# Row sums of the last unit made on TensorE from the split probabilities, with the reciprocal ahead of the copies

## What was changed

For the last unit alone (v0 = 31), each chunk of the weighing begins with two more matmuls: a 128x128 matrix of ones (rounded once, at the start, by ScalarE) times `pT_hi` and times `pT_lo`, accumulated in `ps_s`. VectorE's additions into `acc` and the two matmul groups over `acc` are left out for this unit. The reciprocal of the last unit is taken in two instructions, one of each half of the partitions, and stands before VectorE's copy of `pcT` in place of after it. The chain of the layer norm (VectorE and ScalarE) moves from the start of slot 33 to behind the scaling into `attT`.

```diff
+        ones_r = sb("ones_r", [P, 2, T], F32R)
...
+            act.activation(ones_r[:], ones[:].unsqueeze(1).to_broadcast([P, 2, T]), ACT.Copy
+                           ).then_inc(ones_ready, 1)
             split_ctxT(0, 0)
...
-                if u0 == NU + 1 and c == 0:
+                if u0 == NU + 1 and c == 7:
                     roots(2, slice(0, NT - 1))
...
+                def take_sums():
+                    dve.wait_ge(sum_ps, i * 4 + (u0 - 1))
+                    wait(dve, att_ready, i * 4 + (u0 - 2))
+                    if u0 <= NU:
+                        dve.reciprocal(rinv[:], ps_x[:, 0:4 * T]).then_inc(rinv_ready, 1)
+                    else:
+
+                        dve.reciprocal(rinv[0:T, :], ps_s[0:T, 0, 0:4 * T])
+                        dve.reciprocal(rinv[T:P, :], ps_s[T:P, 0, 4 * T:8 * T]).then_inc(rinv_ready, 1)
...
-                if c == 0 and finished(u0):
+                if c == 0 and finished(u0) and u0 <= NU:
                     accumulate(u0 - 2, NC - 1)
-                if u0 == NU + 1 and c == 0:
-                    dve.wait_ge(x1_stats_ready, NT - 1)
-                    means(range(NT - 1))
-                    inverse_roots(2, range(NT - 1))
+                if u0 == NU + 1 and c == 1:
+                    take_sums()
                 if finished(u0) and c == 2:
                     dve.wait_ge(pv_done, i * (4 * NC) + NC * (u0 - 1))
                     dve.tensor_copy(pcT[:, 1, :], ps_o[:, 1, :]).then_inc(pc1_ready, 1)
...
-                    if c >= NP_:
+                    if c >= NP_ and u0 < NU:
                         dve.wait_ge(acc_done, i * 48 + (12 * (u0 - 1) + max(c - NP_, 1)))
-                    elif finished(u0):
+                    elif c < NP_ and finished(u0):
                         dve.wait_ge(acc_done, i * 48 + (12 * (u0 - 1)))
...
-                if weighed(u0) and c >= 2:
+                if weighed(u0) and u0 < NU and c >= 2:
                     accumulate(u0 - 1, c - 1)
-                if finished(u0) and c == LAG:
-                    dve.wait_ge(sum_ps, i * 4 + (u0 - 1))
-                    wait(dve, att_ready, i * 4 + (u0 - 2))
-                    dve.reciprocal(rinv[:], ps_x[:, 0:4 * T]).then_inc(rinv_ready, 1)
+                if finished(u0) and u0 <= NU and c == LAG:
+                    take_sums()
...
+                if u0 == NU + 1 and c == 7:
+                    dve.wait_ge(x1_stats_ready, NT - 1)
+                    means(range(NT - 1))
+                    inverse_roots(2, range(NT - 1))
...
                     pe.wait_ge(lo_done, at + 1)
+                    if v0 == NU - 1:
+                        if k == 0:
+                            pe.wait_ge(ones_ready, 1)
+                            pe.wait_ge(s_ready, NC * NU)
+                        for j, p in enumerate((pT_hi, pT_lo)):
+                            last = pe.matmul(ps_s[:, 0, :], ones_r[0:w].rearrange("p e q -> p (e q)"),
+                                             p[0:w, at0 % NH_, :], start=k == 0 and j == 0,
+                                             stop=k == NC - 1 and j == 1)
+                        if k == NC - 1:
+                            last.then_inc(sum_ps, 1)
...
-                if finished(u0) and c == 1:
+                if finished(u0) and u0 <= NU and c == 1:
                     pe.wait_ge(acc_done, i * 48 + (12 * (u0 - 2) + 12))
                     for o, cols in enumerate(even_odd(acc)):
                         last = pe.matmul(ps_x[T * o:T * o + T, 0:4 * T], ones[:], cols, start=True, stop=True)
```

More of the change, by code:

```diff
@@ L120, in cross_attention @@
         sum_ps = sem("sum_ps")
+        ones_ready = sem("ones_ready")
         rinv_ready = sem("rinv_ready")
```

## The computation

```python
x = x + xattn(layernorm(x), ctx)      # x [16, 64, 256], ctx [16, 1601, 256]
# xattn, 16 heads of 64:
scores = einsum('bhld,bhrd->bhlr', q, k) * SCALE
attn   = softmax(scores, axis=-1)     # exp / row sum over the 1601 rows of ctx
out    = einsum('bhlr,bhrd->bhld', attn, v)
return out.reshape(B, L, 1024) @ Wo
x = x + attn2(layernorm(x))           # next block
x = x + experts(layernorm(x))
```

## Baseline

| | before |
|---|---|
| time, median of 3 runs (lowest to highest) | 1653.82 us (1653.75 to 1654.32) |
| the profiled execution's own time, its span | 1652.56 us, 1650.8 us |
| busy share of the span: TensorE, VectorE, ScalarE, GpSimd | 97%, 72%, 60%, 57% |
| TensorE's granted clock, mean | 0.994 |
| stretch 1360 to 1384 us: TensorE, VectorE, ScalarE, GpSimd busy | 21.75, 22.83, 15.82, 19.39 us of 24 |
| stretch 1384 to 1393 us: TensorE, VectorE, ScalarE, GpSimd busy | 5.66, 3.81, 0.60, 0.11 us of 9 |

### Profiler output for the unedited kernel

How to read it: one execution, slowest core, us unless ns; L and a number is a source line. 1 busy time by engine, 2 the same in 40 slices (tenths; PEclk the granted TensorE clock), 3 DMA queues, 4 the chain that set the end, 5 groups by cost and what they waited for, 6 DMA issues and landing times. The chain is left out here.

```text
span 1650.8 us, 27385 instructions
## 1 busy us (share of the span) xinstructions
PE 1600.6 (97%) x8976; PEld 1266.4 (77%) x8976; DVE 1193.9 (72%) x1734; ACT 990.9 (60%) x1675; POOL 947.4 (57%) x606
## 2 busy tenths in 40 slices
PE   5999999999999999999999999999999998889999
PEld 4777778777787778777877787778777775568888
DVE  3878776777777777777777777777787877676555
ACT  3666665666566656675666667665666664653332
POOL 1567565757575656666565766666666656551120
PEclk9999999999999999999999999999999999999999
DMA  5202020101011111111111111111111001101110
GB/s 189 80 11 71 11 71 11 55 25 46 28 49 33 49 33 39 42 39 44 39 43 39 43 39 42 39 43 39 43 39 42 20 1 53 49 1 58 39 38 25
DMA packets 59322, 70.13 MB, mean 42 GB/s; under 512 B 3745, under 2 KB 58289, under 8 KB 59185
## 3 DMA queue, kind: packets, MB, share of 16 engines
q1 hardware_dynamic: 59184, 68.42, 13.2%
HBM read 67.36 MB, written 1.05 MB: 41 GB/s over the span
## 5 line engine op out<-in xcount | busy, mean ns | idle before, releaser
L269 POOL TENSOR_TENSOR pT_lo<-pex,pT_hi 128x512 fp32r<-128x512 f32 (+1 forms) x416 | 598.6, 1450 | 247.9 <-ACT pT_hi L337 245.4
L331 ACT ACTIVATE sT<-ps_s 128x512 f32<-128x512 f32 (+1 forms) x416 | 247.9, 596 | 453.7 <-DVE smax L472 350.6
L435 DVE TENSOR_TENSOR acc<-acc,pex 128x512 f32<-128x512 f32 (+1 forms) x352 | 364.3, 1035 | 0.1
L553 PE MATMUL ps_s<-qk_hi,ctxT_hi 128*128 128x512 f32 (+1 forms) x832 | 340.1, 409 | 8.2 <-issue 3.0
L567 PE MATMUL ps_o<-pT_hi,ctx_hi 128*128 128x512 f32 (+1 forms) x832 | 333.5, 401 | 4.5 <-POOL pT_lo L269 3.5
L472 DVE TENSOR_TENSOR smax<-ps_s,smax 128x512 f32<-128x512 f32 (+1 forms) x352 | 241.4, 686 | 125.1 <-PE ps_s L553 122.4
L553 PE MATMUL ps_s<-qk_lo,ctxT_hi 128*128 128x512 f32 (+1 forms) x832 | 329.6, 396 | 0.0
L567 PE MATMUL ps_o<-pT_lo,ctx_hi 128*128 128x512 f32 (+1 forms) x832 | 329.4, 396 | 0.0
L553 PE MATMUL ps_s<-qk_hi,ctxT_lo 128*128 128x512 f32 (+1 forms) x832 | 328.7, 395 | 0.0
L567 PE MATMUL ps_o<-pT_hi,ctx_lo 128*128 128x512 f32 (+1 forms) x832 | 327.2, 393 | 0.0
L461 DVE TENSOR_TENSOR pex<-sT,ps_m 128x512 f32<-128x512 f32 (+1 forms) x416 | 277.6, 674 | 7.8 <-PE ps_m L592 6.5
(11 more groups left out here) (165 smaller groups left out, 1789.3 us busy)
## 6 DMA issues: line engine op xcount, KB each, us to landing
ctx_raw<-in_ctx_dram SPq DMA_DIRECT2D x64, 384.0 KB, 3.7
ctxT_raw<-in_ctxT_dram SPq DMA_DIRECT2D x48, 384.0 KB, 3.8
w_raw<-in_experts_dram SPq DMA_DIRECT2D x10, 768.0 KB, 4.7
ctxT_raw<-in_ctxT_dram SPq DMA_DIRECT2D x16, 449.0 KB, 3.5
ctx_raw<-in_ctx_dram SPq DMA_DIRECT2D x16, 65.0 KB
wq<-in_Wq_dram SPq DMA_DIRECT2D x1, 1024.0 KB, 5.5
wkT<-in_WkT_dram SPq DMA_DIRECT2D x1, 1024.0 KB, 8.1
wv<-in_Wv_dram SPq DMA_DIRECT2D x1, 1024.0 KB, 7.3
```

The lines of the kernel that those rows point to most:

```text
L269: pool.tensor_tensor(pT_lo[0:w, m0 % NH_, :], pex[0:w, m0 % NP_, :], pT_hi[0:w, m0 % NH_, :].bitcast(F32), ALU.subtract).then_inc(lo_done, 1)
L331: act.activation(sT[0:w, c, :], ps_s[0:w, BANK[c], :], ACT.Copy).then_inc(s_ready, 1)
L435: dve.tensor_tensor(acc[0:wk, :], q, p, ALU.add).then_inc(acc_done, 1)
L553: last = pe.matmul(ps_s[0:w, BANK[c], :], a[:, t, keys(c)], b[:, u0 % 2, t, u0 // 2 % 2, :], start=t == 0 and k == 0, stop=t == KT - 1 and ...
```

## Measured

Change in run time: +0.29%.

| | before | after |
|---|---|---|
| time, median (lowest to highest), 11 runs each | 1655.55 us (1653.37 to 1658.4) | 1660.26 us (1657.65 to 1663.0) |
| ratio, 95% interval | | 1.0029 (1.0019 to 1.0039) |
| profiled execution: span, mean granted clock | 1650.8 us, 0.994 | 1660.2 us, 0.988 |

A forecast was written before the change was run, and what follows sets the result against it. The prediction took the chain at the cross attention's end as the bound: TensorE paces the last unit, then two reciprocals, copy, wv product and scaling, 3.0 us later. Sum 1653.8 + 3.0 = 1656.8 us; range 1655.3 to 1658.9.

The forecast's parts named there:

- TensorE becomes the pacer of the last unit, and ends 1.5 us later: Last unit: 26 more matmuls at 0.23 us, 1.84 us per chunk of eight; last turn ends at 1386.1 instead of 1384.6.
- Two reciprocals of half the partitions cost as much as two whole ones: VectorE, last unit: each half still goes through 256 elements per partition; together 3.4 us, ending at 1388.3.
- The scaling starts 3.0 us later: End of the cross attention: after the pcT copy and wv product, scaling starts at 1390.35 us where it was 1387.37.
- The sum of 1656.8 us: Whole kernel: 1653.8 us plus 3.0 us for the later scaling, just inside 0.2%; within 0.2% had chance 0.52.
- The fall of the clock in the longer idle stretch: Ahead of the wv product: TensorE idles about 2.5 us, clock falls, some 1.7 us more, 1658.5 us; no chance of its own.
- The base of 1653.8 us: Whole kernel before the change: the starting time to which the prediction added its 3.0 us.
- The layer-norm chain costs and gives nothing: VectorE: chain moved into the 3.8 us wait for wo; it was not on the path, so no effect.
- The copy behind the reciprocals: VectorE's copy of pcT stands behind the two reciprocals and starts at 1388.3 us in place of 1384.88.

## Looking back

### Why the prediction was wrong

The main cause of the outcome: the scaling into attT, for which the whole kernel waits at the end of the cross attention, comes 3.1 us late, and TensorE, idle for 3.04 us on the way to it, falls to half its clock, so that the products with wv and wo take 1.3 to 2.7 us longer. Of the 3.1 us, 1.75 come from the reciprocal of the last unit, which is now two instructions of half the partitions each, and 1.4 from the added matmuls. The kernel measured 1.0029 of before (1.0019 to 1.0039), 4.7 us by the medians; its three profiles lose 4.46, 5.61 and 5.85 us up to the end of the cross attention. Either delay by itself loses more than half of what the changed kernel lost in its first profile, since the clock falls behind either: the split reciprocal alone, put into the kernel before, cost 4.34 us up to there and 1.0030 in time, and the added matmuls with one undivided reciprocal 2.61 us and 1.0025.

- **TensorE becomes the pacer of the last unit, and ends 1.5 us later: right.** Its last matmul started 25.99 us behind the unit before, where it had been 24.60, so 1.4 us later. Eight matmuls per chunk at 0.23 us leave hardly a wait: from 1360 to 1384 us TensorE was busy for 23.97 of 24 us, where it had been 21.75.
- **Two reciprocals of half the partitions cost as much as two whole ones: right.** They took 1.75 and 1.76 us, beside 1.75 for the whole one (the prediction added 3.4 us for the two; its own row gives 3.5). With nothing but this split put into the kernel before, the scaling into attT started 1.77 us later and the kernel took 1.0030 of before. With one reciprocal for both halves in the changed kernel, the distance from unit 30 to the end of the cross attention shrank from 36.74 to 34.89 us (32.28 before); the time, 1.0025 (1.0014 to 1.0037), can't be told from that of the changed kernel. The Trainium skill ("VectorE: DVE Perf Modes", section "Why `tensor_reduce` can't reduce along partition axis") has each partition as a lane of its own, along which the data stream; the trace agrees, at 1.75 us for 64 partitions and for 128.
- **The scaling starts 3.0 us later: right.** With the clock kept up by fillers it was 3.06 us late (30.65 beside 27.59 us), and the end of the cross attention 3.13.
- **The sum of 1656.8 us: wrong, and this is the step that failed.** It ended with those 3.0 us, at an undisturbed clock. The fall of the clock in the longer idle stretch was named, priced at 1.7 us, and kept out of the likeliest case as the strongest way to the other side. It is the normal case: all three profiles of the changed kernel show it, with wv and wo together at 6.2, 7.4 and 7.6 us, and neither profile of the kernel before does, at 4.89. Its size came out at 1.3 to 2.7 us. The prediction put the idle stretch at about 2.5 us, but its own times make it 3.0 (from 1386.1 to 1389.1), and 3.04 was measured. Twelve matmuls that nobody reads, put into the idle stretch, kept the clock at 1.00 and brought wv and wo back to 4.89 us. Timed beside each other, that kernel took 1.0013 of before and the changed one 1.0037. (Five earlier runs of the filled kernel had given 1.0042; what those five lost is open.)
- **The base of 1653.8 us was low.** It was the median of 3 runs; over 11 runs the kernel before took 1655.55 us. So of the 3.5 us by which 1656.8 missed 1660.26, half lies in the base, which says nothing about the change, and half in what the change cost beyond 3.0 us, which the profiles put down to the clock. The prediction's case with the fall of the clock had 4.7 us over the base, as the medians do; that they agree so closely is in part luck, since the three profiles lose 4.46 to 5.85 us.
- **The layer-norm chain costs and gives nothing: right.** In the changed kernel the chain ran on VectorE from 1390.80 to 1392.96 us, and VectorE then still waited 2.93 us for the product with wo. In the kernel before, with the order of the change alone (the reciprocal ahead of the copy, the chain behind the scaling), attT started 0.5 us earlier and the time was the same (0.9994, 0.9984 to 1.0005).
- **The copy behind the reciprocals** was told as a step of the chain, as if its place mattered. With the copy moved ahead again, attT started at 30.70 in place of 30.85 us and the time was 1.0038: the scaling needs the two reciprocals in either order.

A gain of the kind that the change was after shows in the distance. With one reciprocal and the sums from the rounded probabilities alone (half the added columns), attT starts 1.3 us earlier than before. The clock then falls behind an idle stretch of 1.10 us, and the time is that of before (0.9994). With fillers there and at the change of the programs it was 0.9986 of before (0.9976 to 0.9997). But the same fillers at the change of the programs, with the sums left to VectorE's additions and only the order changed, gave 0.9990 (0.9981 to 0.9998). So the times don't show that the sums on TensorE bring anything of their own; the end of the cross attention comes 0.74 us earlier with them (31.11 beside 31.85 us behind the last matmul of unit 30, one profile each).

### What to carry to other kernels

A reciprocal on VectorE that was cut into two by partitions cost twice (3.5 in place of 1.75 us); lay the operands out so that one instruction covers all partitions, above all where the next engine waits for it. A delay ahead of TensorE is not priced by its length alone: the matmuls behind it may run at half the clock, so count them at either level, and take as the likeliest case the one that the kernel's own idle stretches show. Where work is late anyway, matmuls that nobody reads can hold the clock, if they are cut to fit the idle stretch; ones too long gave back most of what they won.

### What the runs showed that was not expected

- The clock fell to 0.50 behind idle stretches of TensorE as short as 1.10 and 1.12 us (once already in wv, once in wo behind 0.52 us more). It did not fall behind two of 0.94 and 0.96 us with 1.17 us of work between, in two profiles of the kernel before. What tells these apart is not settled. The Trainium skill ("TensorE: Matmul & The Clock Gate", Part 1) lets the gate follow how busy the engine has been of late; the two levels of these traces (1.00 and 0.50) and the fillers that held it at 1.00 agree.
- The same kernel differs by some 5 us from run to run (1657.65 to 1663.0 us for the changed one). The longer runs have the lower mean clock: 1655.9 us of span at 0.991, 1661.2 at 0.986. Much of such a spread can lie in the self attention, where the clock falls more in some executions than in others: from the last matmul of unit 30 (the last before the part that the change touches) to the first of the experts, two profiles of the kernel before differ by 4.74 us (110.09 and 114.83), with equal distances to the end of the cross attention and granted clocks of 0.93 and 0.87 from 1400 to 1450 us. Changes of a few microseconds are read more safely from one stretch of several profiles than from the medians.
- A filler of 128 columns in full fp32 took 0.235 us and two rows of the timeline, not the 0.13 us per row that its transposes suggested.
